# Expert rows weighted in their slots and added by accumulating scatters: a graph layer with 16 experts

## The chip, the cores and the metric

The program runs on one core of a Trainium2 chip. The metric is the device time of the whole program in microseconds (us). The engines are named as in the profile: PE (matrix multiply, with PEld its weight load), DVE (vector), ACT (scalar), POOL (GpSimd) and SP, which here only issues DMAs. PE, DVE, ACT, POOL and SP each run their own instruction stream; semaphores tie them together.

## The reference

The input x has 3125 rows of 256 numbers, with 50000 edges. The layer adds to x a graph network over the edges and an attention-like mixing term, and then a block of experts. Only the experts matter here:

```python
    xn2 = _layernorm(x)
    gate_logits = xn2 @ gate_w + gate_b
    topk_vals, topk_idx = jax.lax.top_k(gate_logits, 2)
    topk_w = softmax(topk_vals)
    # of 16 experts: relu(xn2 @ w1[e] + b1[e]) @ w2[e] + b2[e], 256 -> 512 -> 256
    y = xn2 + sum over the two chosen experts of topk_w * expert_out
    x = x + _layernorm(y) * gamma + beta
```

The reference computes all 16 experts for each row and picks two. The kernel computes only the two chosen ones.

## The kernel before

Row number p * 25 + t of the 3125 rows lies in partition p (125 of them) of tile t (25 tiles, in 5 groups of 5). After the graph network and the mixing term (the first 1020 us or so) the program has four stages.

**Second pass** (`second_pass`, five groups). The rows are normalised into `xn2` in SBUF (L1478), and POOL stores each group to `xn2_rows` in DRAM with one DMA (`rows_out`, L715). The gate's products and the two best experts of each row follow. Meanwhile SP loads the 16 experts' weights into the buffer `big` (L550).

**Routing** (L1497 to L1559, nearly all on DVE). ACT takes the exponential of the score difference (L1032). DVE waits for the stores of `xn2_rows` (L1500), because the next buffers overwrite `xn2`, counts the rows of each expert (L1502 to L1508), hands the counts to PE (L2016 to L2018), and gives each of the 6250 (row, choice) pairs a slot. Slots come in 64 tiles of 128, and all slots of a tile have one expert, so no row stands twice in a tile. Three large comparisons (L1533, L1536, L1538) and a run of matmuls (L2025) turn this into `tok_gather` (which row a slot reads) and `tok_scatter` (where its result goes). The softmax weights are finished by three small steps (L1543 to L1545). SP loads `b2_x`, a 2 MB broadcast, and gamma and beta at the end of this stage (L569 to L571).

**Expert loop** (64 tiles n). POOL gathers 128 rows of `xn2_rows` with an indirect DMA (L731), up to four tiles ahead. PE transposes them (L2038), DVE copies the transposed rows out of PSUM (L1569) and fetches the expert's first matrix (L1567), PE multiplies (L2049), ACT applies bias and relu (L1045), PE multiplies again (L2060), DVE adds the bias into one of two `y_rows` buffers (L1576), and POOL scatters them with an indirect DMA to `moe_rows` (L740). A row's first choice goes to row r of `moe_rows` and its second to N + r, so scatters touch different rows, and two may be under way. The buffer is written again when the scatter of two tiles before has landed (`y_out`). POOL's own order is: gather n + 4, wait for y of tile n, scatter n. For 25 of the tiles it then adds beta to one tile of x (L745).

```python
            for n in range(NT):
                if n + 4 < NT:
                    gather_tokens(n + 4)
                pool.wait_ge(s.y_ok, n + 1)
                pool.indirect_dma_start(moe_rows, ...)
```

**Final stage** (five groups g). Once all scatters have landed (L574), SP issues six loads per group (L579): first choices, second choices and the rows themselves, each in two parts by partitions (112 and 13). DVE forms first choice times weight plus row (L1625), then second choice times weight plus that (L1628), and the moments (L1631, L1634). ACT takes the root (L1061), DVE the reciprocal (L1611), ACT normalises (L1064). POOL multiplies all 25 tiles by gamma (L749) and adds x to those tiles of a group that are not in `VECTOR_ADDS` (L752); DVE adds the others (`residual`, L1618). DVE's order is: moments of group g, reciprocal of g - 1, additions of g - 2. SP stores each group (L585).

## Time and profile before

| what | us |
|---|---|
| median of 3 runs | 1478.68 |
| lowest and highest run | 1476.43, 1479.61 |
| the profiled execution | 1474.45 |
| its span, first to last instruction | 1472.80 |

The rows below come from the profiled execution, with times from the start of its span. The span is 1.65 us shorter than that execution's own time, and that execution is 4.23 us under the median. Busy time is time in which an engine worked; DMA-issuing, waiting and branching are not counted, except that the DMAs that POOL issues (L715, L731, L740) stand in the profile as work of POOL. The granted TensorE clock is 0.89 of full speed over the span.

### The profile page before, as it was taken

What the parts mean: (1) busy time and instruction counts of PE and PEld (TensorE: products, weight loads), DVE (VectorE), ACT (ScalarE), POOL (GpSimd) and SP (SyncE); (2) the same over time, 40 slices, a digit from 0 to 9 for tenths busy, and PEclk for the clock granted to TensorE, in tenths of its full rate; (3) what the DMA queues carried; (4) which work ended last, traced back from release to release, by engine and by line L of the source; (5) the groups of instructions that cost most, each with busy time, mean ns of one, the idle gap of its engine ahead of it and who ended that gap; (6) DMA issues with size and microseconds to landing.
All of it is one profiled execution on the core that took longest, in us unless ns stands there. A gap on an engine that the chain in (4) does not pass through costs nothing.

```text
span 1472.8 us, 24547 instructions
## 1 busy us (share of the span) xinstructions
PE 1134.1 (77%) x6668; PEld 795.6 (54%) x6669; DVE 912.7 (62%) x2128; ACT 528.6 (36%) x1408; POOL 870.9 (59%) x968
## 2 busy tenths in 40 slices
PE   6799969899757777878778777877982699999900
PEld 4575533344334444545445445545872699999800
DVE  7599989999935555555555555654457334433366
ACT  3567656777313222322222222322330133322312
POOL 5362249999866676666766766662002377755426
PEclk9899979999878998898899889988995899999955
DMA  5000000000032222223222233324660322222292
GB/s 156 18 25 15 15 12 1 0 0 0 25 97 86 90 89 87 91 86 93 86 86 90 90 116 120 117 86 67 204 209 18 111 68 71 71 68 71 61 255 93
DMA packets 50219, 115.78 MB, mean 79 GB/s; under 512 B 11113, under 2 KB 24783, under 8 KB 50040
## 3 DMA queue, kind: packets, MB, share of 16 engines
q0 software_dynamic: 26832, 74.54, 17.2%
q1 hardware_dynamic: 23336, 40.64, 9.1%
q8 instruction: 23, 0.38, 0.1%
q14 instruction: 28, 0.23, 0.0%
HBM read 97.15 MB, written 17.99 MB: 78 GB/s over the span
## 4 chain that ended last, share of the span: by engine, by line
PE 45%; issue 16%; DVE 13%; another core or an unknown queue 10%; POOL 5%; DMA 3%; ACT 3%; DVEq 3%; SPq 1%; POOLq 0%; ACTq 0%
PE bank L1798 11%; PE bank L2049 8%; PE bank L2060 8%; POOL big L647 3%; PE bank L1743 2%; DVE node_buf L1260 2%; DVE big L1187 2%; PE bank L1858 2%; PE bank L1963 2%; PE bank L1850 2%; PE bank L1760 2%; PE bank L1669 1%; DVE big L1213 1%; PE bank L1827 1%
## 5 line engine op out<-in xcount | busy, mean ns | idle before, releaser
L706 POOL DMA_INDIRECT big<-msg_rows,const x416 | 424.7, 1021 | 189.7 <-issue 100.4
L1260 DVE TENSOR_TENSOR node_buf<-node_buf,bank 125x256 f32 x416 | 174.3, 419 | 273.4 <-PE bank L1798 112.3
L1798 PE MATMUL bank<-big 128*128 128x256 f32 x832 | 261.6, 444 | 70.7 <-DVE node_buf L1260 51.5
L1798 PEld LDWEIGHTS bank<-big 128*128 128x128 f32 x832 | 164.6, 217 | 125.5 <-DVE node_buf L1260 65.1
L951 ACT ACTIVATE big<-bank 128x500 f32<-128x500 f32 (+1 forms) x208 | 110.2, 570 | 261.8 <-remote 183.0
L1187 DVE TENSOR_SCALAR big<-bank,big 125x416 bf16<-125x416 f16 x400 | 179.5, 475 | 0.0
L691 POOL TENSOR_TENSOR big<-big 125x512 f32<-125x512 f32 x125 | 142.2, 1174 | 10.5 <-PE bank L1743 9.2
L1045 ACT ACTIVATE mid<-bank,const 128x128 f32<-128x128 f32 x256 | 73.0, 368 | 207.5 <-PE bank L2049 191.6
L647 POOL TENSOR_TENSOR big<-big 125x256 f32<-125x256 f32 (+1 forms) x100 | 55.4, 554 | 112.4 <-ACT big L772 106.5
L2060 PE MATMUL bank<-big,mid 128*128 x512 | 121.0, 380 | 0.0
L1669 PE MATMUL bank<-big 125*128 125x416 bf16 x400 | 102.0, 346 | 21.8 <-DVE big L1187 11.7
L740 POOL DMA_INDIRECT moe_rows<-mid,const x64 | 71.7, 1121 | 76.8 <-DVE mid L1576 73.6
L2060 PEld LDWEIGHTS bank<-big,mid 128*128 128x128 f32 x512 | 92.4, 190 | 10.0 <-issue 0.2
L1669 PEld LDWEIGHTS bank<-big 125*128 125x128 f16 x400 | 36.4, 98 | 88.3 <-DVE big L1187 38.9
L1576 DVE TENSOR_TENSOR mid<-bank,node_buf 128x256 f32<-128x256 f32 x64 | 27.2, 424 | 91.5 <-PE bank L2060 78.7
L1850 PE MATMUL bank<-big,const 96*128 96x250 bf16 (+1 forms) x416 | 66.4, 286 | 19.3 <-issue 11.8
L1700 PE MATMUL bank<-mid,big 128*125 128x384 f32 x200 | 79.4, 522 | 1.8 <-DVE big L1106 1.8
L731 POOL DMA_INDIRECT mid<-xn_rows,const x64 | 63.0, 984 | 28.0 <-issue 11.6
L789 ACT ACTIVATE big<-big 125x128 f16<-125x128 f16 x170 | 78.7, 482 | 1.0
L1186 DVE TENSOR_SCALAR big<-bank,big 125x128 f16<-125x128 f16 x230 | 74.9, 326 | 0.0
L1858 PE MATMUL bank<-big 128*32 128x250 f32 (+1 forms) x832 | 71.6, 411 | 0.6 <-issue 0.3
L784 ACT ACTIVATE big<-const,big 125x128 f16<-125x128 f16 x170 | 63.9, 395 | 14.2 <-ACT big L789 9.4
(304 smaller groups left out, 2018.2 us busy)
## 6 DMA issues: line engine op xcount, KB each, us to landing
big<-L_ffn_w SPq DMA_DIRECT2D x32, 512.0 KB
big<-msg_rows,const POOLq DMA_INDIRECT x416
big<-moe_rows SPq DMA_DIRECT2D x10, 560.0 KB
msg_rows<-big SPq DMA_DIRECT2D x25, 125.0 KB
xn_rows<-mid POOLq DMA_DIRECT2D x5, 625.0 KB, 5.6
x_buf<-x SPq DMA_DIRECT2D x5, 560.0 KB
big<-xn_rows SPq DMA_DIRECT2D x5, 560.0 KB
out<-big SPq DMA_DIRECT2D x5, 560.0 KB
```

What stands on the lines that cost most here:

```text
L647: chain.add(pool.tensor_tensor(part[:, :, 0:w], part[:, :, 0:w], part[:, :, w:2 * w], ALU.add))
L691: pool.tensor_tensor(pairs[:, h, :].rearrange("p (d i) -> p d i", i=DH), k[:, h, 0:DH].unsqueeze(1).broadcast_to([P, 16, DH]), windows(k[: ...
L706: pool.indirect_dma_start(msgs[n % (2 * GB)], None, msg_rows, bass.IndirectOffsetOnAxis(edge_idx[:, n:n + 1], 0)).then_inc(msgs_in[n % (2 ...
L951: act.activation(q_pairs[:, c % 2, 2 * b:2 * b + 2, 0:P * tiles], bview(2 + b, 2, P * tiles), ACT.Square).then_inc(s.q_pairs_ok, 1)
L1187: dve.tensor_scalar(hot_q, iota_ps[0:P, :], col(slot_q), col(pow_loc), ALU.is_equal, ALU.mult).then_inc(s.col_hot_ok, 1)
L1260: dve.tensor_tensor(rows, rows, agg_ps[2 * half + j][0:P, :], ALU.add).then_inc(s.agg_add, 1)
L1669: mm(sort_ps, hot_d, hot_q, skip_group_check=True, **group).then_inc(s.col_mm, 1)
L1798: mm(agg_ps[k % 4], hot_src[:, turn, k, :], msgs[slot], start=True, stop=True, skip_group_check=True).then_inc(s.agg_mm, 1)
L1850: last = mm(bview(2 + b, 2, w)[:, h % 2, :], sel[0:96, c, :], qT[:, g, w * h:w * h + w], start=True, stop=True, skip_group_check=True)
L1858: last = mm(bank[g][32 * h:32 * h + 32, 0:P * tiles], kv[:, g, c, 32 * h:32 * h + 32], q_pairs[:, c % 2, h, 0:P * tiles], start=False, sto ...
L2049: last = mm(bview(2 + j % 2, 4, 128)[:, f, :], w1_turn[j % 2][:, FF * k + 128 * f:FF * k + 128 * f + 128], tokT[:, j % 2, k, :], start=k = ...
L2060: last = mm(bank[6 + j % 2][:, 0:D], hidT[:, j % 2, c, :], w[:, D * c:D * c + D], start=c == 0, stop=c == 3)
```

## The change

The softmax weights of a row travel with the row. `xn2_rows` gets two more columns, 256 and 257, and SP stores the weights of all 3125 rows into them with one DMA of 8-byte pieces, as soon as the weights are there. For that, the three small weight steps move from behind L1538 to behind L1508, and POOL waits for this store (`weight_in`) ahead of its first gather. `rows_out` stores each group twice: into the 256 first columns of `xn2_rows`, and into a new array `sum_rows`. A gather then brings 258 numbers per slot. DVE picks the slot's weight out of the two with one small instruction per tile (`slot_weight`; `not_second` is 2 in slots of a first choice, so that the minimum takes the larger weight there). ACT multiplies y by it (`scale_tile`, behind the relu of the next tile). POOL's scatter adds to `sum_rows` instead of writing: both choices of a row now go to the same place, in different tiles, so each scatter waits until the one before it has landed. The gather waits for `tokT_ok` instead of `tokT_mm`, since the weights are read out of `tok_rows` after the transposes.

In the final stage two of the three loads of a group are gone, and so are L1625 and L1628. One more addition of x per group goes from POOL to DVE. Several semaphores are merged to make room; what waits for what stays as it was there. The diff, without the semaphores' renaming:

```diff
-VECTOR_ADDS = (3, 4)
+VECTOR_ADDS = (1, 3, 4)
...
-        out_row = c.take([NT])
+        not_second = c.take([NT])
...
-        tok_rows = m.take([4, D])
+        tok_rows = m.take([4, D + 2])
+        slot_weight = m.take([NT])
...
-        pick1 = m.take([T, D], parts=P)
-        own = m.take([T, D], parts=P)
...
-        xn2_rows = nc.dram_tensor("xn2_rows", (N, D), F32).ap()
-        moe_rows = nc.dram_tensor("moe_rows", (2 * N + 2 * SLOT, D), F32).ap()
+        xn2_rows = nc.dram_tensor("xn2_rows", (N, D + 2), F32).ap()
+        sum_rows = nc.dram_tensor("sum_rows", (N + 2 * SLOT, D), F32).ap()
...
+            sp.wait_ge(s.weight_ok, 1)
+            sp.dma_start(tiled(xn2_rows)[:, :, D:D + 2], weight).then_inc(s.weight_in, 16)
             sp.wait_ge(s.route_mm, 3)
-            sp.dma_start(b2_x, ffn_b2.partition_broadcast(128)).then_inc(s.late_in, 16)
...
+            sp.dma_start(b2_x, ffn_b2.partition_broadcast(128)).then_inc(s.broadcast_in, 16)
...
-                for view, dram in ((pick0, moe_rows[0:N]), (pick1, moe_rows[N:2 * N]), (own, xn2_rows)):
-                    for lo, hi in ((0, 112), (112, P)):
-                        sp.dma_start(view[lo:hi, rows, :], tiled(dram)[lo:hi, rows, :]).then_inc(fin_in[g], 16)
+                for lo, hi in ((0, 112), (112, P)):
+                    sp.dma_start(pick0[lo:hi, rows, :], tiled(sum_rows[0:N])[lo:hi, rows, :]).then_inc(rows_in[g], 16)
...
-                pool.dma_start(tiled(xn2_rows)[:, bass.ds(g * G, G), :], xn2[:, turn, :, :]).then_inc(xn2_out[turn], 16)
+                pool.dma_start(tiled(xn2_rows)[:, bass.ds(g * G, G), 0:D], xn2[:, turn, :, :]).then_inc(xn2_out[turn], 16)
+                pool.dma_start(tiled(sum_rows[0:N])[:, bass.ds(g * G, G), :], xn2[:, turn, :, :]).then_inc(xn2_out[turn], 16)
...
-            pool.wait_ge(xn2_out[0], 16 * 3)
-            pool.wait_ge(xn2_out[1], 16 * 2)
+            pool.wait_ge(xn2_out[0], 32 * 3)
+            pool.wait_ge(xn2_out[1], 32 * 2)
+            pool.wait_ge(s.weight_in, 16)
             pool.wait_ge(s.tok_ok, 1)
             pool.wait_ge(s.route_mm, 3)
...
-                    pool.wait_ge(s.tokT_mm, n - 3)
+                    pool.wait_ge(s.tokT_ok, n - 3)
...
                     gather_tokens(n + 4)
-                pool.wait_ge(s.y_ok, n + 1)
-                pool.indirect_dma_start(moe_rows, bass.IndirectOffsetOnAxis(tok_scatter[:, n:n + 1], 0),
-                                        y_rows[:, n % 2, :], None).then_inc(y_out[n % 2], 16)
+                pool.wait_ge(s.y_scaled, n + 1)
+                if n:
+                    pool.wait_ge(y_out[(n - 1) % 2], 16 * ((n - 1) // 2 + 1))
+                pool.indirect_dma_start(sum_rows, bass.IndirectOffsetOnAxis(tok_scatter[:, n:n + 1], 0),
+                                        y_rows[:, n % 2, :], None, compute_op=ALU.add).then_inc(y_out[n % 2], 16)
...
+            def scale_tile(n, turn):
+                act.wait_ge(s.tokT_ok, n + 1)
+                act.wait_ge(s.y_ok, n + 1)
+                act.activation(y_rows[:, turn, :], y_rows[:, turn, :], ACT.Copy,
+                               scale=slot_weight[:, bass.ds(n, 1)]).then_inc(s.y_scaled, 1)
+
...
                     relu_tile(i, j, e[j])
+                    if not (at(i, (0,)) and j == 0):
+                        scale_tile(i * 4 + j - 1, (j + 1) % 2)
...
+            scale_tile(NT - 1, 1)
...
-                    act.activation(pick0[:, t, :], pick1[:, t, :], ACT.Identity, scale=rstd[:, t:t + 1],
+                    act.activation(pick0[:, t, :], pick0[:, t, :], ACT.Identity, scale=rstd[:, t:t + 1],
...
-            dve.wait_ge(xn2_out[0], 16 * 3)
-            dve.wait_ge(xn2_out[1], 16 * 2)
+            dve.wait_ge(xn2_out[0], 32 * 3)
+            dve.wait_ge(xn2_out[1], 32 * 2)
...
             dve.tensor_tensor(count_x[:, 1:NX], last_slot[:, 1:NX], last_slot[:, 0:NX - 1], ALU.subtract).then_inc(s.route_rows_ok, 1)
+            dve.wait_ge(s.act_route_ok, 2)
+            step(dve.tensor_scalar(weight[:, :, 0:1], weight[:, :, 1:2], 1.0, None, ALU.add))
+            step(dve.reciprocal(weight[:, :, 0:1], weight[:, :, 0:1]))
+            dve.tensor_tensor(weight[:, :, 1:2], weight[:, :, 1:2], weight[:, :, 0:1], ALU.mult).then_inc(s.weight_ok, 1)
             dve.wait_ge(s.route_rows_ok, 2)
...
-            dve.wait_ge(s.act_route_ok, 2)
-            step(dve.tensor_scalar(weight[:, :, 0:1], weight[:, :, 1:2], 1.0, None, ALU.add))
-            step(dve.reciprocal(weight[:, :, 0:1], weight[:, :, 0:1]))
-            chain.add(dve.tensor_tensor(weight[:, :, 1:2], weight[:, :, 1:2], weight[:, :, 0:1], ALU.mult))
...
-            step(dve.scalar_tensor_tensor(out_row, picks, float(N), unused, ALU.mult, ALU.add))
-            dve.scalar_tensor_tensor(tok_scatter, ids, float(MID - N), out_row, ALU.add, ALU.add).then_inc(s.tok_ok, 1)
+            dve.tensor_scalar(not_second, picks, 2.0, 2.0, ALU.is_lt, ALU.mult)
+            dve.scalar_tensor_tensor(tok_scatter, ids, float(MID), unused, ALU.add, ALU.add).then_inc(s.tok_ok, 1)
...
                 dve.wait_ge(s.tokT_mm, n + 1)
+                dve.scalar_tensor_tensor(slot_weight[:, bass.ds(n, 1)], tok_rows[:, j % 4, D + 1:D + 2], not_second[:, bass.ds(n, 1)],
+                                         tok_rows[:, j % 4, D:D + 1], ALU.add, ALU.min)
                 dve.tensor_copy(tokT[:, j % 2, :, :], bview(j % 2, 2, 128)).then_inc(s.tokT_ok, 1)
...
-                dve.wait_ge(fin_in[g], 6 * 16)
+                dve.wait_ge(rows_in[g], 64)
                 for t in tiles:
-                    last = dve.scalar_tensor_tensor(pick0[:, t, :], pick0[:, t, :], weight[:, t, 0:1], own[:, t, :], ALU.mult, ALU.add)
-                step(last)
-                for t in tiles:
-                    last = dve.scalar_tensor_tensor(pick1[:, t, :], pick1[:, t, :], weight[:, t, 1:2], pick0[:, t, :], ALU.mult, ALU.add)
-                step(last)
-                for t in tiles:
-                    last = dve.bn_stats(stats[:, t, :], pick1[:, t, :])
+                    last = dve.bn_stats(stats[:, t, :], pick0[:, t, :])
                 step(last)
```

## Rows read from the trace of the kernel before

**Rows 1.** Busy time by stretch: us, PE, PEld, DVE, ACT, POOL, granted clock, DMA share, GB/s.
```profile
1200.00:1230.00 30.00, 30.00 (x212) 28.36 (x211) 11.97 (x24) 9.12 (x32) 23.90 (x25) 1.00 0.22 70
1398.00:1424.00 26.00, 0.00 (x0) 0.00 (x0) 13.56 (x44) 1.25 (x3) 0.20 (x1) 0.55 0.95 253
1424.00:1472.00 48.00, 0.00 (x0) 0.00 (x0) 35.57 (x77) 12.65 (x28) 31.49 (x40) 0.50 0.47 132
```

**Rows 2.** Chain that ended last, in order of time, expert loop: start us, us, what.
```profile
1198.20 1.73 PE bank L2060 x8
...
1201.93 1.73 PE bank L2060 x8
...
1396.40 2.41 DMA moe_rows<-mid,const
```

**Rows 3.** Timeline of the final stage: start us, us, instruction.
```profile
1398.88 1.58 SPq L579 DMA_DIRECT2D big<-moe_rows  x4
...
1408.57 2.07 DVE L1625 SCALAR_TENSOR_TENSOR big<-big,const 125x256 f32<-125x256 f32 x5 [12.45 <-DMA big<-xn_rows]
...
1423.80 0.97 POOL L749 TENSOR_TENSOR big<-big,node_buf 125x256 f32<-125x256 f32 x1 [26.43 <-ACT big L1064]
...
1467.35 1.26 DVE L1618 TENSOR_TENSOR big<-big,x_buf 125x256 f32<-125x256 f32 x2 [4.25 <-POOL big L749]
```

**Rows 4.** Chain that ended last, in order of time, routing stage.
```profile
1112.60 1.00 DVE mid L1502
...
1115.89 0.18 DVE const L1508
...
1117.45 0.24 DVE const L1513 x2
...
1146.32 1.45 POOL mid L731
```

**Rows 5.** Groups by line, final stage: busy us, mean ns, idle before.
```profile
L749 POOL TENSOR_TENSOR big<-big,node_buf 125x256 f32<-125x256 f32 x25 | 20.8, 842 | 37.8 <-ACT big L1064 37.8
L1628 DVE SCALAR_TENSOR_TENSOR big<-big,const 125x256 f32<-125x256 f32 x25 | 16.0, 705 | 0.2
...
L752 POOL TENSOR_TENSOR big<-big,x_buf 125x256 f32<-125x256 f32 x15 | 11.5, 764 | 1.2
L1631 DVE BATCH_NORM_STATS2 const<-big 125x6 f32<-125x256 f32 x25 | 8.7, 412 | 0.2
```

**Rows 6.** Timeline of the expert loop around one scatter.
```profile
1199.16 0.97 POOL L731 DMA_INDIRECT mid<-xn_rows,const  x1 [0.16 <-issue]
...
1200.18 0.42 DVE L1576 TENSOR_TENSOR mid<-bank,node_buf 128x256 f32<-128x256 f32 x1 [1.52 <-PE bank L2060]
...
1200.88 1.19 POOL L740 DMA_INDIRECT moe_rows<-mid,const  x1 [0.75 <-DVE mid L1576]
...
1202.01 1.14 ACT L1045 ACTIVATE mid<-bank,const 128x128 f32<-128x128 f32 x4 [2.64 <-issue]
1202.09 0.73 POOL L745 TENSOR_TENSOR x_buf<-x_buf,node_buf 125x256 f32<-125x256 f32 x1
```

**Rows 7.** Source view of L715, the store of normalised rows.
```profile
L715 POOL DMA_DIRECT2D xn_rows<-mid x5: 522/522/607, 1043.8 to 1105.7; - x5
...
DMA to landing us min/median/max: 4.2/5.6/6.0
```

**Rows 8.** Timeline of the routing stage.
```profile
1143.19 0.32 DVE L1544 RECIPROCAL const<-const 125x25 f32<-125x25 f32 x1
```

**Rows 9.** DMA view of 101 to 104 us, one message store: 40 slices in tenths; packets.
```profile
DMA  0000000000000000231334242233233321100000
...
DMA packets 130, 0.13 MB, mean 43 GB/s; under 512 B 5, under 2 KB 130, under 8 KB 130
```

**Rows 10.** Timeline of the SP queue at that store.
```profile
101.46 5.26 SPq L544 DMA_DIRECT2D msg_rows<-big  x2
```

**Rows 11.** DMA view of 1198 to 1202 us: 40 slices in tenths.
```profile
DMA  0000000099640000000000000000987864000000
```

More of the change, by code:

```diff
@@ L95, in __init__ @@
     def __init__(self, sem):
-        self.x_in = sem("x_in")
         self.edges_in = sem("edges_in")
@@ L101, in __init__ @@
         self.proj_in = sem("proj_in")
-        self.extra_in = sem("extra_in")
-        self.bias_zero = sem("bias_zero")
+        self.broadcast_in = sem("broadcast_in")
         self.bias_in = sem("bias_in")
@@ L218, in __init__ @@
         self.y_ok = sem("y_ok")
+        self.weight_ok = sem("weight_ok")
+        self.weight_in = sem("weight_in")
+        self.y_scaled = sem("y_scaled")
         self.beta_ok = sem("beta_ok")
@@ L484, in program @@
         y_out = [sem(f"y_out{k}") for k in range(2)]
-        fin_in = [sem(f"fin_in{g}") for g in range(T // G)]
+        rows_in = [sem(f"rows_in{g}") for g in range(T // G)]
         block = ctx.enter_context(nc.Block())
@@ L535, in _ @@
             for g in range(1, T // G):
-                sp.wait_ge(s.x_in, 32 * g)
+                sp.wait_ge(rows_in[g - 1], 32)
                 load_x(g)
             for view, dram in EXTRA:
-                sp.dma_start(view, dram).then_inc(s.extra_in, 16)
+                sp.dma_start(view, dram).then_inc(s.broadcast_in, 16)
             with sp.Fori(0, T // G) as g:
@@ L567, in _ @@
                 load_expert(e)
+            sp.wait_ge(s.weight_ok, 1)
+            sp.dma_start(tiled(xn2_rows)[:, :, D:D + 2], weight).then_inc(s.weight_in, 16)
             sp.wait_ge(s.route_mm, 3)
-            sp.dma_start(b2_x, ffn_b2.partition_broadcast(128)).then_inc(s.late_in, 16)
-            sp.dma_start(gamma_bc, gamma.partition_broadcast(P)).then_inc(s.late_in, 16)
-            sp.dma_start(beta_bc, beta.partition_broadcast(P)).then_inc(s.late_in, 16)
+            sp.dma_start(b2_x, ffn_b2.partition_broadcast(128)).then_inc(s.broadcast_in, 16)
+            sp.dma_start(gamma_bc, gamma.partition_broadcast(P)).then_inc(s.broadcast_in, 16)
+            sp.dma_start(beta_bc, beta.partition_broadcast(P)).then_inc(s.broadcast_in, 16)
             for k in range(2):
@@ L1077, in moments @@
                     if t % G == 0:
-                        dve.wait_ge(s.x_in, 32 * (t // G + 1))
+                        dve.wait_ge(rows_in[t // G], 32)
                     last = dve.bn_stats(stats[:, t, :], x_sb[:, t, :])
@@ L1120, in encode @@
                 step(dve.tensor_scalar(neg_val, val_dst, -1.0, None, ALU.mult))
-            dve.memset(bias_bc[0:96, :], 0.0).then_inc(s.bias_zero, 1)
+            chain.add(dve.memset(bias_bc[0:96, :], 0.0))
             moments(0, G)
@@ L1473, in second_pass @@
                     dve.wait_ge(s.xn2T_mm, g * G - G)
-                    dve.wait_ge(xn2_out[turn], (g - turn) * 8)
+                    dve.wait_ge(xn2_out[turn], (g - turn) * 16)
                 for j in range(G):
@@ L1594, in _ @@
             take_in(0, 1, e[1])
-            dve.wait_ge(s.late_in, 48)
+            dve.wait_ge(s.broadcast_in, 96)
             four_tiles(0)
```

11 lines of the change are left out of this document (5 added, 6 removed).

## The prediction

> **What bounds the kernel now.** I read the busy time by stretch first, since the change touches three stages with different limits. In the expert loop PE is busy 30.00 of 30 us while DVE has 11.97 and POOL 23.90 [rows 1]: the loop goes at PE's pace. The chain gives that pace, one tile from one L2060 to the next, 1201.93 - 1198.20 = 3.73 us [rows 2]. The final stage begins when the last scatter has landed, 1396.40 + 2.41 = 1398.81 [rows 2], and lasts to the span's end at 1472.80, so 74.0 us. In its first 26 us the DMAs are busy 0.95 of the time at 253 GB/s, and POOL works 0.20 us; in the next 48 us DVE is busy 35.57 and POOL 31.49 [rows 1]. So loads bound it first, then DVE: the first group's six loads reach L1625 only at 1408.57, and POOL's first gamma comes at 1423.80 [rows 3]. The routing stage is a chain of DVE steps that ends when POOL issues the first gather at 1146.32 [rows 4].
>
> **The change, part by part.**
>
> *Final stage.* Two of three loads per group go, 6.4 of 9.6 MB. Today six loads (1.92 MB, 7.6 us at 253 GB/s) take 1408.57 - 1398.88 = 9.7 us, so 2.1 us are latency. One group of 0.64 MB then takes 2.5 + 2.1 = 4.6 us, and the others follow 2.5 us apart. L1628 goes, 16.0 us of DVE time [rows 5], and its twin L1625, of about the same size. What is late next is worked out from the landing of the last scatter: group 0 lands at 4.6; its moments take 5 x 0.35 (8.7 / 25 of L1631 [rows 5]) plus about 0.45, so 6.8; but DVE does the moments of group 1 (landed 7.1, done 9.3) ahead of the reciprocal of group 0, so ACT starts at 9.7 and POOL at 10.3. From there POOL is the bound: 25 gammas at 0.842 and, with one addition per group moved to DVE, 10 additions at 0.764 [rows 5], together 21.05 + 7.64 = 28.7 us, to 39.0. DVE has some 4 us of work per group against POOL's 5.7, and ACT about 3, so both stay beside POOL. The tail is today's: the last L1618 ends at 1467.35 + 1.26, some 0.6 behind POOL, and 4.2 us before the span's end. The sum is 43.8 against 74.0: a gain of **30.2 us**. If POOL's operations all took what the first did under DVE's load, 0.97 for a gamma [rows 3], the gain is 27.0; if all took 0.73, as L745 once did [rows 6], 33.4.
>
> *Double store of the normalised rows.* The last store is issued at 1105.7 and the quickest landed in 4.2 us [rows 7], so near 1109.9; DVE needs it at 1112.60 [rows 4], 2.7 us later. Now two transfers go. The second adds 2.5 us (0.64 MB at 253 GB/s) to 4.2; the first is cut into 625 pieces of 1 KB where there were 125 of 5 KB, and its issue of 0.52 us may take up to five times that, 2.6. The landing falls between 1112.4 and 1116.2, and DVE's wait grows by 0 to 3.6 us. I take **1.4**, below the middle, as other issues of 128 pieces take 0.97 [rows 6] even with indices. The earlier groups have some 15 us each, so they hide theirs.
>
> *Moved weight steps.* Three steps, the longest 0.32 [rows 8], under 0.96 in all, come to stand between L1508 (ends 1116.07) and L1510. DVE then waits for PE's counts until 1117.45 [rows 4], 1.4 us with one small step in it, so they cost nothing; without that cover it would be 0.9.
>
> *Weight store, a new wait.* SP stores 3125 pieces of 8 bytes; POOL waits for them ahead of its first gather, and everything in the loop is behind that. SP has nothing else to do until L569, which may start late behind it; its data are needed only by the first L1576, some 16 us after the first gather. The nearest row is a message store from the same 125 partitions: 125 packets of 1 KB with 5 small ones, which are completions, so 5 DMA engines, busy in 19 slices of 0.075 us, 1.43 us [rows 9]: 25 packets per engine, 57 ns each. It began 0.74 us after its issue [rows 10]. So 625 pieces per engine take 35.6 us. Issue: 1112.60 + 1.4 + 3.5 (L1502 to L1508) + 0.9 = 1118.4; landed 1118.4 + 0.74 + 35.6 + an estimated 0.4 = 1155.2. The gather is due at 1146.32: **8.9 us late**, the 1.4 included. Spread over 16 engines it would be hidden (1.4 left); at twice the time per piece, another 35.6 late. I take the row's rate, as a packet of 1 KB should not be quicker than one of 8 bytes. The Trainium skill speaks against this: by "DMA: Bandwidth & Descriptors", section "Specifications", pieces under 512 bytes make the DMA read, modify and write. No row shows small pieces stored to DRAM, and the sum by it is that of the second rival.
>
> *Scale and slot weight.* ACT's new instruction per tile covers twice the columns of one L1045 (1.14 / 4), so at most 0.57 us; ACT is idle 2.64 us there [rows 6]. It stands behind the relu of the next tile, so that is not delayed; the scatter comes 0.55 later, which the pace doesn't feel. DVE's 64 small instructions, 0.32 at most, stand before the copy that PE waits for, while PE is in 1.73 us of L2060 [rows 2]: nothing; uncovered, 20 us. Gathers of 258 numbers run four tiles ahead: nothing.
>
> *Accumulating scatters in series.* No row shows one. Period of the series: issue to landing, plus a wake-up of about 0.1. A plain scatter takes 2.41 [rows 2], which is the lower end, with 0.97 of issue in it; inside the loop the issue is 1.19 [rows 6], so 2.6. An accumulate also reads its destination. The upper end is a whole gather ahead of a whole scatter: a gather issued at 1199.16 [rows 6] moves its data from 1200.8 to 1201.4 [rows 11], with landing 2.5, so 2.5 + 2.41 = 4.9. Nearest is the plain scatter, with the same issue and write; I add one burst of reading, 0.6 [rows 11], and 0.2 for a longer issue on POOL: 3.4 in the loop, a period of 3.5 against PE's 3.73. POOL's own sum also fits: idle 0.75 us ahead of its scatter in a tile with a beta addition of 0.73 [rows 6], and it gathers while the scatter is under way. So **0** in the loop. At its end the last two tiles' L2060 follow each other without L2049, 1.73 apart, and the series shows: the scatter before the last goes at 1396.40 - 1.73 + 0.55 = 1395.2, the last at 1398.4, landing at 1401.6 (3.2 each, with the short issue), **2.8 us** later than now.
>
> *Sum.* -30.2 + 8.9 + 2.8 = **-18.5 us**. From the profiled execution's 1474.45 that is 1456.0; that execution is 4.23 below the median of 1478.68, from which it is **1460.2**.
>
> **The rivals.** *First, the series becomes the bound; slower.* If issue to landing passes 3.6, POOL, not PE, sets the loop's pace, 64 times over; DVE then waits for `y_rows` and PE for DVE. At 3.9 (period 4.02) the 18.5 us are used up, since 18.5 / 64 = 0.29. At the upper end, period 5.0, it costs 64 x 1.27 = 81 us and twice 1.7 at the end: 1545. Halfway between, at a period of 4.5, 1510. For it: POOL's issue may take longer, with a third access per row to prepare, and read and write may follow each other row by row. Against: scatter bursts are only 0.4 us long [rows 11], so even doubled work per row adds little. The Trainium skill, "DMA: Bandwidth & Descriptors", "Rules for kernel authors", says that an accumulate reads its destination and writes it later with nothing held in between; it gives no duration, and no row shows one. Chance 0.30.
>
> *Second, small pieces are slow; slower.* At 114 ns per piece the weight store lands 35.6 us later, and all of it is on the path: 1496. It decides from 57 + 18.5 / 625 = 87 ns on. For it speaks only the rule named above. Chance 0.08.
>
> *Third, the weight store is hidden*, because it spreads over more engines or goes faster: 7.5 us less, 1453. Against it are the 5 completions [rows 9]. Chance 0.10.
>
> **How the numbers follow.** The forecast has 0.48; its own range is 1455 to 1475: the final stage's bounds are -3 to +3, those of the double store -1 to +2, and a loop period of up to 3.9 would add 64 x 0.17 = 11. A strip of 0.04 lies between the forecast and the first rival, with a period near 4.02 and no difference. A measurement of this kernel tells 0.2% from no change, 3 us. Faster: 0.48 + 0.10 = 0.58; same 0.04; slower 0.30 + 0.08 = 0.38. The range goes from 1449, the third rival with the quickest final stage, to 1512, and so leaves out half of the first rival, 0.15, and little else.
>
> **What would show it.** Right: PE still busy 30 of 30 us in the loop with L2060 3.73 apart; POOL's idle time ahead of its scatter ended by ACT's scaling; the first gather near 1155, its wait ended by the weight store; from the last landing to the end some 44 us with POOL nearly without gaps from 10 us on. Wrong: L2060 4 us apart or more with POOL waiting for `sum_rows`; a first gather before 1149 or after 1165; a long issue of the scatter on POOL, over 1.7 us; in the last stage DVE or loads ending POOL's waits.

## The result, and the profile after

The changed kernel takes 1523.76 us (median of 10 runs, 1519.39 to 1528.45) against 1479.09 for the kernel before, run 10 times beside it: 1.0317 times as long, with a 95% interval of [1.0295, 1.034]. It is slower by 45 us where 18.5 us less were forecast, and the time lies above the range.

The profiled execution after took 1524.98 us, with a span of 1523.3. The spans differ by 50.5 us and the medians by 44.7, since the profiled execution before lies 4.6 us under its median here and the one after 1.2 over it. Its three stages against those of the kernel before (spans from one profiled execution each):

| us | before | after | difference | forecast |
|---|---|---|---|---|
| start of the span to the first gather | 1146.3 | 1154.3 | +8.0 | +8.9 |
| of it, from the first store of normalised rows on | 102.5 | 107.8 | +5.3 | +8.9 |
| first gather to the last landing | 252.5 | 326.8 | +74.3 | +2.8 |
| last landing to the end | 74.0 | 42.2 | -31.8 | -30.2 |
| span | 1472.8 | 1523.3 | +50.5 | -18.5 |

2.7 of the first 8.0 us lie ahead of the second pass, which the change doesn't touch: the first store is issued at 1043.8 us before [rows 7] and at 1046.5 after. In the profiles of this study that moment lies anywhere from 1041.7 to 1058.4, so stages are compared by their lengths.

**The loop.** Busy time by stretch, as in [rows 1] (the loop, then the final stage in two parts):

```profile
1200.00:1230.00 30.00, 24.71 (x163) 21.82 (x161) 11.91 (x25) 9.40 (x30) 19.37 (x16) 1.00 0.33 53
...
1481.00:1493.00 12.00, 0.00 (x0) 0.00 (x0) 6.57 (x31) 2.38 (x6) 1.25 (x2) 0.50 0.91 235
1493.00:1523.30 30.30, 0.00 (x0) 0.00 (x0) 18.24 (x46) 11.52 (x25) 24.81 (x34) 0.50 0.38 119
```

PE was busy 30.00 of 30 us in the loop and is now busy 24.71, and the DMAs move less per second (53 GB/s for 70): no engine in this row is busy all the time, and the DMA share is 0.33. Such a loop waits for something, and the source view of the scatter, L744, says for what:

```profile
L744 POOL DMA_INDIRECT sum_rows<-mid,const x64: 1562/1826/1902, 1172.7 to 1477.4; - x64
its engine sat idle before it (us, times) until:
  DMA sum_rows<-mid,const: 91.7, 58
...
who waited for it (us, times):
  DVE mid L1590: 128.7, 59
```

In 58 of 64 tiles POOL's wait ended with the landing of the scatter before. DVE's bias addition (L1590, formerly L1576) waited for landings too, 128.7 us in all, since `y_rows` has two buffers and a late scatter frees them late. PE's waits, however, ended elsewhere. The source view of the gathers, L733, names who waited for them, and under it stands the same row of L731 in the kernel before:

```profile
L733 POOL DMA_INDIRECT mid<-xn_rows,const x64: 942/989/1462, 1154.3 to 1455.5; - x64
...
who waited for it (us, times):
  PE bank L2046: 56.4, 55
```

```profile
L731 POOL DMA_INDIRECT mid<-xn_rows,const x64: 942/974/1447, 1146.3 to 1381.5; - x64
...
  PE bank L2038: 10.1, 2
```

PE is idle for 47.5 us between the first scatter and its own last work, and 46.7 of them end with the landing of gathered rows (the rest of the 56.4 lies ahead of that). The timeline shows how a late scatter comes to delay a gather:

```profile
1249.71 1.83 POOL L744 DMA_INDIRECT sum_rows<-mid,const  x1 [1.07 <-issue]
1251.01 1.30 POOL L749 TENSOR_TENSOR x_buf<-x_buf,node_buf 125x256 f32<-125x256 f32 x1
...
1252.48 0.99 POOL L733 DMA_INDIRECT mid<-xn_rows,const  x1 [0.17 <-issue]
...
1255.31 0.44 PE L2046 MATMUL bank<-const,mid 128*128 128x128 f32 x2 [0.82 <-DMA mid<-xn_rows,const]
```

POOL works in its own order, so the gather stands behind a scatter that waited. It is the 22nd gather, and the 22nd tile is the one that PE transposes at 1255.31: PE has used up the rows gathered ahead and takes the next ones as they land. A longer lead of the gathers was not tried; the period of the series, which is told next, has no gather in it.

The chain that ended last shows one step of the series (start, us, what):

```profile
1249.71 3.99 DMA sum_rows<-mid,const
1253.70 0.02 issue
1253.72 0.02 POOLq L743
1253.74 0.77 issue
1254.51 4.08 DMA sum_rows<-mid,const
```

A scatter is issued at 1249.71 and has landed 3.99 us later; L743, POOL's wait, is over at 1253.74; and only 0.77 us after that the next scatter starts. The period is 1254.51 - 1249.71 = 4.80, and 4.84 in the mean over tiles 9 to 59, where L2060 came every 3.73 [rows 2]. Times 64, the 1.11 more are 71 of the 74.3 us.

**The start.** The timeline of the routing stage:

```profile
1108.53 1.68 POOL L715 DMA_DIRECT2D xn_rows<-mid  x1 [11.56 <-DVE mid L1491]
...
1110.21 0.55 POOL L716 DMA_DIRECT2D sum_rows<-mid  x1
...
1121.01 0.99 DVE L1515 TENSOR_TENSOR mid<-const 125x800 f32<-125x800 f32 x1 [5.66 <-DMA sum_rows<-mid]
...
1124.40 0.17 DVE L1523 TENSOR_SCALAR const<-const 125x25 f32<-125x25 f32 x1
...
1125.17 0.95 SPq L568 DMA_DIRECT2D xn_rows<-const  x1
...
1154.32 1.42 POOL L733 DMA_INDIRECT mid<-xn_rows,const  x1 [9.78 <-DVE const L1571]
```

DVE's count (L1515, formerly L1502) waited 5.66 us for the second store. The weight store (L568) is issued at 1125.17; the first gather at 1154.32 was released by DVE's L1571, the slot numbers, as before. The weight store had long landed, as the DMA view of 1126 to 1134 us shows (40 slices of 0.2 us):

```profile
DMA  0000444445555565565555565556565652000000
...
DMA packets 3130, 0.03 MB, mean 3 GB/s; under 512 B 3130, under 2 KB 3130, under 8 KB 3130
```

From the first packet to the last, 1126.76 to 1132.70, its 3125 pieces of 8 bytes take 5.94 us. Counted as in the prediction, by the five packets beyond the 3125 as the completions of five engines, that is 9.5 ns per piece on each.

**The final stage** went as forecast:

```profile
1481.17 4.07 SPq L579 DMA_DIRECT2D big<-sum_rows  x10
...
1491.67 0.72 POOL L753 TENSOR_TENSOR big<-big,node_buf 125x256 f32<-125x256 f32 x1 [12.69 <-ACT big L1077]
```

POOL's first multiplication by gamma comes 10.5 us after the first load (10.3 after the landing was forecast; it was 24.9 in [rows 3]), POOL is busy 24.81 of the last 30.3 us, and the span ends 42.2 us after the landing (43.8 forecast).

### The profile page after: what moved, and what is told of

Its sections match the earlier page's. It is cut to its first block, busy times and chain, and to the rows that moved or that the text cites. A ratio compares the mean times of both kernels' runs of the same rounds, so it can differ in the third digit from the quotient of the medians.

```text
span 1523.3 us, 24862 instructions
## 1 busy us (share of the span) xinstructions
PE 1162.3 (76%) x6668; PEld 806.3 (53%) x6669; DVE 907.7 (60%) x2147; ACT 557.4 (37%) x1472; POOL 911.6 (60%) x968
## 4 chain that ended last, share of the span: by engine, by line
PE 28%; DMA 19%; issue 17%; another core or an unknown queue 11%; DVE 11%; POOL 6%; ACT 3%; DVEq 2%; SPq 1%; POOLq 0%; ACTq 0%
DMA sum_rows<-mid,const 16%; PE bank L1806 10%; POOL big L647 3%; DVE node_buf L1273 2%; PE bank L1751 2%; PE bank L1858 2%; PE bank L1866 2%; DVE big L1200 2%; PE bank L1971 2%; PE bank L1768 2%; PE bank L1677 1%; DVE big L1226 1%; DVEq L1273 1%; DMA x_buf<-x 1%
## 5 line engine op out<-in xcount | busy, mean ns | idle before, releaser
L1806 PE MATMUL bank<-big 128*128 128x256 f32 x832 | 267.7, 452 | 57.9 <-DVE node_buf L1273 49.6
L1806 PEld LDWEIGHTS bank<-big 128*128 128x128 f32 x832 | 168.9, 223 | 115.6 <-DVE node_buf L1273 67.4
L744 POOL DMA_INDIRECT sum_rows<-mid,const x64 | 113.1, 1768 | 110.5 <-DMA sum_rows<-mid,const 91.7
L647 POOL TENSOR_TENSOR big<-big 125x256 f32<-125x256 f32 (+1 forms) x100 | 55.4, 554 | 111.7 <-ACT big L776 105.7
L1590 DVE TENSOR_TENSOR mid<-bank,node_buf 128x256 f32<-128x256 f32 x64 | 27.1, 424 | 135.1 <-DMA sum_rows<-mid,const 128.7
L1056 ACT ACTIVATE mid<-mid 128x256 f32<-128x256 f32 x64 | 32.6, 509 | 190.4 <-DVE mid L1590 190.4
L1858 PE MATMUL bank<-big,const 96*128 96x250 bf16 (+1 forms) x416 | 69.9, 297 | 22.9 <-issue 11.7
L733 POOL DMA_INDIRECT mid<-xn_rows,const x64 | 64.4, 1006 | 27.4 <-issue 13.9
L937 ACT ACTIVATE big<-bank 96x1000 bf16<-96x1000 bf16 (+1 forms) x26 | 25.1, 967 | 142.4 <-remote 120.3
```

The costliest lines, as they stand in the source:

```text
L647: chain.add(pool.tensor_tensor(part[:, :, 0:w], part[:, :, 0:w], part[:, :, w:2 * w], ALU.add))
L744: pool.indirect_dma_start(sum_rows, bass.IndirectOffsetOnAxis(tok_scatter[:, n:n + 1], 0), y_rows[:, n % 2, :], None, compute_op=ALU.add). ...
L1806: mm(agg_ps[k % 4], hot_src[:, turn, k, :], msgs[slot], start=True, stop=True, skip_group_check=True).then_inc(s.agg_mm, 1)
L1858: last = mm(bview(2 + b, 2, w)[:, h % 2, :], sel[0:96, c, :], qT[:, g, w * h:w * h + w], start=True, stop=True, skip_group_check=True)
```

## The experiments

Each kernel ran beside the kernel before on the same chip; ratios are to that, and below 1 is faster. A *start* here is the time from the first store of normalised rows to the first gather, a *period* the mean from scatter to scatter over tiles 9 to 59, and *final* the time from the first load of the final stage to the span's end, each of one profiled execution. The kernel before has a start of 102.5, a period of 3.73 and a final stage of 73.9; the changed kernel 107.8, 4.84 and 42.1.

| run | what | ratio [95%] | start | period | final |
|---|---|---|---|---|---|
| e1_plain_series | series of plain scatters | 0.9831 [0.9807, 0.9856] | 108.5 | 3.75 | 42.1 |
| e2_add_free | adding scatters, no series | 0.9879 [0.9847, 0.9911] | 107.9 | 3.84 | 42.7 |
| e3_plain_free | plain, no series | 0.9826 [0.9799, 0.9853] | 108.0 | 3.75 | 42.1 |
| e4_one_store | second store left out | 1.0293 [1.0263, 1.0324] | 106.3 | 4.88 | 42.7 |
| e5_pitch | another row pitch | 1.0325 [1.0306, 1.0343] | 107.9 | 4.84 | 42.2 |
| e6_half_columns | half of each row added | 1.01 [1.008, 1.0121] | 108.2 | 4.29 | 42.3 |
| e7_wait_order | two waits exchanged | 1.0052 [1.0035, 1.007] | 108.3 | 4.15 | 42.2 |
| v1_slot_sum | another version | 0.9916 [0.99, 0.9933] | 106.6 | 3.75 | 55.4 |
| v2_wide_rows | v1, store uncut | 0.9888 [0.987, 0.9905] | 102.3 | 3.79 | 54.1 |
| v3_three_operands | v2, other additions | 0.9897 [0.988, 0.9913] | 102.3 | 3.79 | 55.4 |

### The addition or the series? Three kernels

e1_plain_series: the scatter writes instead of adding, and still waits for the one before. A row keeps only what was written last, so the sums are left out.

```diff
-                                        y_rows[:, n % 2, :], None, compute_op=ALU.add).then_inc(y_out[n % 2], 16)
+                                        y_rows[:, n % 2, :], None).then_inc(y_out[n % 2], 16)
```

> The scatter writes instead of adding; it still waits until the one before it has landed. A row then keeps only what was written last, so the sums are left out. Theory A (the series is too slow because an accumulating scatter takes longer to issue and to land): a plain scatter lands some 2.6 us after its issue begins and POOL needs some 0.6 us to go on, 3.2 to 3.3 per tile, under PE's 3.73; the loop returns to 3.73 us per tile and the time falls by 64 x 1.1, to about 1452 us. Theory B (any series has this cost, because of the waits themselves): the period stays above 4.3 us, the time above 1490. Theory C (POOL has too much work per tile): the issue falls from 1.80 to 1.19 us, so the period falls by about 0.6 only, to 4.2, the time to about 1485.

e2_add_free: the scatters add, each choice to rows of its own, and don't wait for each other. The final sum leaves the second choices out.

```diff
-        sum_rows = nc.dram_tensor("sum_rows", (N + 2 * SLOT, D), F32).ap()
+        sum_rows = nc.dram_tensor("sum_rows", (2 * N + 2 * SLOT, D), F32).ap()
...
-                if n:
-                    pool.wait_ge(y_out[(n - 1) % 2], 16 * ((n - 1) // 2 + 1))
```

> The scatter still adds, but first and second choices go to different rows, as in the kernel before, so the wait for the scatter before is gone. The second choices are left out of the final sum. Theory A: POOL's own work per tile is 1.8 + 1.0 + some 0.6 of gaps, 3.4 us, so tiles without a beta addition go at PE's 3.73; the 25 tiles with one (1.3 us more) may need 4.7; the time falls to between 1452 (hidden) and 1477. Theory B: the same as A. Theory C: the period stays near 4.8 and the time within 10 us of 1524.

e3_plain_free: both edits together; the second choices are left out here too.

> Neither adding nor series: plain scatters to different rows, everything else as in the changed kernel. The second choices are left out of the final sum. Theories A, B and C: 3.73 us per tile, about 1450 us, that is the time before plus about 8 us of later first gather, less about 32 us in the final stage. If the time stays above 1500, none of them holds, and the longer gathers, the scaling on ACT or the slot weight on DVE are the cause.

Measured: 1460.96, 1467.16 and 1458.58 us beside 1487.06. Theory A held. The series alone costs nothing that can be told: e1 and e3 have the same period, PE is busy 30.00 of 30 us in both, and POOL's idle time ahead of the scatter is ended by ACT's scaling, not by landings. The source view of e1's scatter:

```profile
L744 POOL DMA_INDIRECT sum_rows<-mid,const x64: 969/989/1417, 1182.8 to 1418.3; - x64
...
  ACT mid L1056: 79.6, 58
...
  DMA sum_rows<-mid,const: 3.5, 2
```

The addition without the series costs 0.1 us per tile (3.84 against 3.75), and only where POOL also adds beta: the period is 4.05 over tiles 8 to 33, and 3.66 from there to tile 59. POOL's work is longer: its 64 scatter instructions take 1624 ns in the mean, plain ones 1014 (e2 and e3, groups by line), and a beta addition behind them 1.41 us in the median where it takes 0.74 in e3:

```profile
L742 POOL DMA_INDIRECT sum_rows<-mid,const x64 | 104.0, 1624 | 48.9 <-ACT mid L1054 39.4 <-issue 9.4
```

```profile
L742 POOL DMA_INDIRECT sum_rows<-mid,const x64 | 64.9, 1014 | 85.6 <-ACT mid L1054 81.2 <-issue 4.4
```

So each by itself is cheap, and the two together cost 1.1 us per tile: the series lays the whole length of an adding scatter, with all that stands between two of them, on the path.

### What in the adding scatter is long? Half of the columns

e6_half_columns adds only 128 of the 256 columns, to an array of half the width; the rest of the result is left out.

```diff
+        sum_half = nc.dram_tensor("sum_half", (N + 2 * SLOT, D // 2), F32).ap()
...
-                pool.indirect_dma_start(sum_rows, bass.IndirectOffsetOnAxis(tok_scatter[:, n:n + 1], 0),
-                                        y_rows[:, n % 2, :], None, compute_op=ALU.add).then_inc(y_out[n % 2], 16)
+                pool.indirect_dma_start(sum_half, bass.IndirectOffsetOnAxis(tok_scatter[:, n:n + 1], 0),
+                                        y_rows[:, n % 2, 0:D // 2], None, compute_op=ALU.add).then_inc(y_out[n % 2], 16)
```

> Series and adding as in the changed kernel, but each scatter adds only the first 128 of a row's 256 numbers, to an array of its own; the expert sums are left out of the result. Theory that bytes count: the issue on POOL stays at 1.8 us, the burst of packets shrinks from 1.24 us to about 0.7, the period from 4.84 to about 4.4 us, the time by 25 to 30 us, to a ratio near 1.013. Theory that rows count, not bytes: the burst keeps over 1.0 us, the period stays above 4.7 and the ratio above 1.025.

Measured: 1491.36 us, ratio 1.01, period 4.29. The chain in the drain, after PE's last work, where nothing else disturbs the series:

```profile
1425.36 3.21 DMA sum_half<-mid,const
...
1428.60 0.02 POOLq L744
1428.61 0.73 issue
1429.34 3.23 DMA sum_half<-mid,const
```

Issue to landing is 3.21 here and 3.67 to 3.78 for whole rows, at the same issue of 1.56. The difference lies in the transfer. In the packet records 128 packets of 512 bytes take 65 ns each in the median and pass in 0.74 us; of 1 KB, 102 ns and 1.24 us. Plain scatters go as 32 packets of 4 KB and pass in 0.4 to 0.5 us, as the first burst of [rows 11] does. The view of the changed kernel's last but one scatter, 1475 to 1477 us in slices of 0.05, where the 16 packets under 512 B are completions:

```profile
DMA  0999359896976869999936221000000000000000
...
DMA packets 144, 0.13 MB, mean 66 GB/s; under 512 B 16, under 2 KB 144, under 8 KB 144
```

So an adding scatter goes row by row, in four times the packets, and its burst shortens with its bytes, to 0.6 with half of them: the theory that bytes count held. With half the bytes the series still binds in 35 of 64 tiles: 1.56 of issue and 0.77 of restart are untouched.

### The restart: the order of two waits

In the chain above 0.77 us pass between the end of POOL's wait and the scatter's start. The chain at the end of e1 has both cases in one kernel: the scatter before the last waits for ACT and starts 0.27 us after it, the last waits for a landing and starts 0.77 us after that.

```profile
1414.30 0.52 ACT mid L1056
1414.81 0.27 issue
1415.08 2.44 DMA sum_rows<-mid,const
...
1417.54 0.02 POOLq L743
1417.56 0.72 issue
1418.29 2.41 DMA sum_rows<-mid,const
```

e7_wait_order exchanges the two waits of the changed kernel and does nothing else.

```diff
-                pool.wait_ge(s.y_scaled, n + 1)
                 if n:
                     pool.wait_ge(y_out[(n - 1) % 2], 16 * ((n - 1) // 2 + 1))
+                pool.wait_ge(s.y_scaled, n + 1)
```

> The changed kernel with POOL's two waits ahead of a scatter exchanged: first for the landing of the scatter before, then for ACT's scaling. In the changed kernel the scatter starts 0.71 to 0.82 us after the landing; where ACT's scaling came last (the series of plain scatters) it started 0.28 us after it. Theory (the 0.8 is what a restart after the landing of POOL's own DMA takes, wherever the wait stands): restart stays at 0.7 to 0.8, period 4.84, ratio to before near 1.032. Rival (it is the price of the wait that stands directly ahead of the DMA): the wait for ACT is met long before, so the scatter starts 0.3 us after the landing, period near 4.35, 64 x 0.5 = 31 us less, ratio near 1.011.

Measured: 1482.61 us beside 1475.79, ratio 1.0052. The rival held, and with more than its figure: from the first gather to the first load of the final stage it is 284.5 us, where the changed kernel has 326.8 and the kernel before 252.6. Of the 74.3 us that this stage lost, 42 go with the order of two lines. The chain of e7 in the drain:

```profile
1418.73 3.82 DMA sum_rows<-mid,const
1422.55 0.27 issue
1422.82 3.65 DMA sum_rows<-mid,const
```

The restart is 0.27 in place of 0.71 to 0.82, and the row of POOLq is gone from the chain. In both kernels L743, the second wait written, is an instruction of its own in POOL's queue, while the first written has none. It goes with the DMA instruction: the semaphore that stands as a condition at L744 in the trace of the changed kernel stands at L743 in that of e7. Where the separate wait ends last (the changed kernel), 0.71 to 0.82 us pass before the scatter starts. Where the wait that the DMA carries ends last (e7, and e1's loop, in which ACT's scaling was the late one), 0.27 or 0.28 are enough. In the loop the issue is shorter too, 1593 ns in the median against 1826; why was not tried. The period falls to 4.15, not to 3.73: issue, transfer and the short restart still add up to 3.9 to 4.1 in the drain, more than PE's 3.73, and the kernel stays 0.5% slower than before.

### The start: two stores, or pieces of 1 KB?

e4_one_store leaves the second store out. `sum_rows` is filled long before from x instead, so that the result lacks the normalised rows in the sum.

```diff
+            sp.dma_start(tiled(sum_rows[0:N]), x_sb).then_inc(s.weight_in, 16)
...
-                pool.dma_start(tiled(sum_rows[0:N])[:, bass.ds(g * G, G), :], xn2[:, turn, :, :]).then_inc(xn2_out[turn], 16)
```

> The second store of each group is left out; instead the input x is written to the array of sums once, early, so the normalised rows are left out of the sums. Theory: the second store is what DVE waits for ahead of L1515 (5.7 us) and what makes the second pass end some 2.7 us later; the first gather comes at 1146 to 1148 us instead of 1154, and the time falls by 5 to 8 us, to about 1517. Rival: the store in pieces of 1 KB is the cause; then the wait stays at 3 us or more and the time falls by under 3 us.

Measured: 1530.33 us, ratio 1.0293. The interval overlaps the changed kernel's, so the start is what tells, 106.3 for 107.8. The rival held. The single store, cut into pieces of 1 KB because a row of `xn2_rows` is now 1032 bytes long, lands 10.3 us after its issue at the quickest, where the uncut one took 4.2 [rows 7], and DVE still waits 3.52 us for it:

```profile
1124.11 0.99 DVE L1516 TENSOR_TENSOR mid<-const 125x800 f32<-125x800 f32 x1 [3.52 <-DMA xn_rows<-mid]
```

So of the 5.66 us the cut makes 3.5 and the second store 2.1.

e5_pitch widens a row to 1152 bytes, to see whether the odd pitch makes the pieces slow.

```diff
-        xn2_rows = nc.dram_tensor("xn2_rows", (N, D + 2), F32).ap()
+        xn2_rows = nc.dram_tensor("xn2_rows", (N, D + 32), F32).ap()
```

> Rows of the array of normalised rows lie 1152 bytes apart instead of 1032 (288 numbers; the 30 idle ones are filled once, early, and gathers bring them along). Theory: the odd pitch makes the store of normalised rows slow; DVE's wait ahead of L1515 falls from 5.7 us to under 2 and the time by about 4 us, ratio to the kernel before about 1.029 where the changed kernel has 1.032. Rival: pieces of 1 KB are slow at any pitch; the wait stays over 4 us.

Measured: 1525.14 us, ratio 1.0325, the same start of 107.9, and DVE waits 5.1 us. The rival held: between 1032 and 1152 bytes the pitch makes no difference. That the cutting does is shown by v2_wide_rows below.

### A version without the addition in DRAM

v1_slot_sum keeps the weights in the slots, and gets rid of the series and of the second store: DVE forms the normalised row plus twice the weighted y in the slot, the two choices of a row go to rows of their own by plain scatters, and the final stage loads both and adds them. (The sum is twice the wanted one; the normalisation takes that out.) The core of its diff:

```diff
+                dve.scalar_tensor_tensor(y_rows[:, j % 2, :], y_rows[:, j % 2, :], slot_weight[:, bass.ds(n, 1)], tok_rows[:, j % 4, 0:D],
+                                         ALU.mult, ALU.add).then_inc(s.y_scaled, 1)
...
-                                        y_rows[:, n % 2, :], None, compute_op=ALU.add).then_inc(y_out[n % 2], 16)
+                                        y_rows[:, n % 2, :], None).then_inc(y_out[n % 2], 16)
...
+                for t in tiles:
+                    last = dve.tensor_tensor(pick0[:, t, :], pick0[:, t, :], pick1[:, t, :], ALU.add)
+                step(last)
```

> A version without adding scatters: DVE forms weight times y plus the gathered row itself in the slot (with both weights doubled, so that the two slots of a row sum to twice the wanted row, which the normalisation takes out), plain scatters go to different rows without a series, the second store is gone, and the final stage loads two arrays and adds them on DVE. Expected: the loop at PE's 3.73 us per tile; DVE waits about 3.5 us for the store, as in the run with one store; from the last landing to the end about 46 us instead of 74, POOL being the bound from the first group on; about 24 us less than the kernel before, ratio 0.984.

Measured: 1464.01 us beside 1477.27, ratio 0.9916: faster than both kernels, but some 11 us short of what was expected. The loop is back at PE's pace, 3.75. The final stage is the miss, 55.4 us for the 46 expected. The timeline of its additions:

```profile
1412.34 1.76 DVE L1635 TENSOR_TENSOR big<-big 125x256 f32<-125x256 f32 x5 [10.30 <-DMA big<-sum_rows]
...
1425.41 4.40 DVE L1635 TENSOR_TENSOR big<-big 125x256 f32<-125x256 f32 x5
```

Five additions take 1.76 us while POOL is idle and 4.40 once POOL multiplies by gamma and adds x, and DVE's work of a group, 8.3 us, sets the pace. The Trainium skill has this in "SBUF — State Buffer", section "Who interferes with whom": a DVE instruction with two inputs in SBUF contends with a GpSimd instruction that reads SBUF. The trace agrees, with 0.35 against 0.88 us for one addition, while the moments (L1638), with one input, take 1.73 us for five in both stretches.

v2_wide_rows gives the rows in SBUF the width of the rows in DRAM, so that the store is uncut again.

```diff
-        xn2 = m.take([2, G, D], parts=P)
+        xn2 = m.take([2, G, D + 2], parts=P)
...
-                pool.dma_start(tiled(xn2_rows)[:, bass.ds(g * G, G), 0:D], xn2[:, turn, :, :]).then_inc(xn2_out[turn], 16)
+                pool.dma_start(tiled(xn2_rows)[:, bass.ds(g * G, G), :], xn2[:, turn, :, :]).then_inc(xn2_out[turn], 16)
```

> The version with the sum in the slot and one store, but the buffer of normalised rows in SBUF is as wide as a row of xn2_rows (258 numbers, the last two zero), so that the store is one piece of 5160 bytes per partition again. Theory (the wait ahead of the first count comes from cutting the store into 1 KB pieces): issue back from 1.65 to about 0.55 us, landing near the 4.2 to 6 of the kernel before, DVE's 3.49 us wait for the store gone, first gather 3.5 us earlier, ratio to before near 0.989 (0.9916 for the version with the cut store). Rival (the place in DRAM, a pitch of 1032 bytes, is what is slow): wait stays at 3 us or more, ratio near 0.9915.

Measured: 1468.47 us beside 1483.77, ratio 0.9888. The source view of its store is that of the kernel before again:

```profile
L717 POOL DMA_DIRECT2D xn_rows<-mid x5: 522/524/607, 1058.4 to 1120.3; - x5
...
DMA to landing us min/median/max: 4.2/5.9/6.1
```

Issue and landing are back, and the start is 102.3. The ratios' intervals of v1 and v2 overlap, so it is the start, 4.2 us shorter, that shows the gain. Of all kernels that compute the whole layer this has the lowest ratio, though the intervals of v1 and v3 overlap its own.

v3_three_operands puts a scalar form in place of the final additions.

```diff
-                    last = dve.tensor_tensor(pick0[:, t, :], pick0[:, t, :], pick1[:, t, :], ALU.add)
+                    last = dve.scalar_tensor_tensor(pick0[:, t, :], pick0[:, t, :], 1.0, pick1[:, t, :], ALU.mult, ALU.add)
```

> The same, with the five final additions of a group made by scalar_tensor_tensor (first choice times 1 plus second choice) in place of tensor_tensor. In the version with the sum in the slot five of these additions took 1.76 us with POOL idle and 4.40 us with POOL working, and DVE set the pace of the final stage with 8.32 us per group. Theory (DVE's plain two-operand form is slowed beside POOL's, the form with a scalar is not): 5 x 0.705 = 3.5 us per group, 0.9 less in four groups, the first group 1.8 us longer, so DVE's pace 7.4 us and the stage some 2 to 3 us shorter: ratio about 0.0015 to 0.002 below that of the other. Rival (both forms are slowed alike beside POOL): no shorter, or longer by 1.8 us through the first group: ratio the same or 0.001 above.

Measured: 1470.82 us, ratio 0.9897, final stage 55.4. The rival held in its first branch: both forms take the same time, alone and beside POOL. (v1, with the other form, has a final stage of 55.4 too.)

```profile
1425.29 1.77 DVE L1636 SCALAR_TENSOR_TENSOR big<-big 125x256 f32<-125x256 f32 x5 [10.21 <-DMA big<-sum_rows]
...
1438.41 4.40 DVE L1636 SCALAR_TENSOR_TENSOR big<-big 125x256 f32<-125x256 f32 x5
```

The 0.705 us of L1628 in [rows 5], from which this was costed, was itself a mean over free and contended stretches: single ones took 473 to 941 ns.

## Why the prediction was wrong

**Final stage: right.** -31.8 for -30.2, bound by POOL from 10.5 us on, with 25 gammas of 769 ns, between the 0.73 and the 0.97 of the bounds.

**Weight steps, scale and slot weight: right.** The three steps (L1523 to L1525) run while PE makes the counts. ACT's scaling takes 0.51 us, and with plain scatters (e1) the loop keeps PE's pace with all of it in place.

**Double store: mis-sized.** The step put the landing between 1112.4 and 1116.2, though the terms named there add up to 1114.5 at most (1109.9 + 2.5 + 2.1). On the same scale, 2.7 us taken off for the earlier stages, it landed at 1118.3 (1120.99), and DVE's wait is 5.66, not 1.4. The issue was within its bounds (1.68 of up to 2.6). What failed is that the landing was put at the 4.2 of an uncut store: cutting into pieces of 1 KB alone lengthens it to 10.3 (e4), and undoing the cut undoes that (v2). The second store adds 2.1, near the 2.5 that was put down for it.

**Weight store: wrong, and to the good.** "A packet of 1 KB should not be quicker than one of 8 bytes" was used as a price, 57 ns a piece; it is only an upper bound, and the pieces took 9.5. The store was done by 1133, and the first gather never waited for it: the mechanism of the third rival. The rule that was weighed there, in the Trainium skill, "DMA: Bandwidth & Descriptors", section "Specifications", has pieces under 512 bytes read, modified and written; whatever that costs is within the 9.5 ns here. That the start came out at +8.0 where +8.9 was forecast is luck: 2.7 of it lie ahead of the change, and the other 5.3 come from the double store, which was put at 1.4, while the 7.5 that the weight store was to add on top are not there.

**Accumulating scatters in series: this is the step that failed.** It was costed at 0 in the loop by a period of 3.5, made of three terms. Against the chain's 4.80:

| term | forecast | measured | by |
|---|---|---|---|
| issue on POOL in the loop | 1.4 | 1.83 | L744 |
| rest until the landing | 2.0 | 2.16 | 3.99 - 1.83 |
| from the landing to the next scatter | 0.1 | 0.81 | 1254.51 - 1253.70 |
| period | 3.5 | 4.80 | |

The transfer, over which most of the argument went, was nearly right. The issue was 0.4 short: 1.83 lies beyond the 1.7 that the text gave as a sign of being wrong. The wake-up, set at "about 0.1" with no row behind it, was 0.7 short and alone would have carried the period past the 4.02 that the text gave as the break-even. 0.1 is what SP needs after a landing (1398.81 to 1398.88). For POOL the rows held 0.28 (L1576 ends at 1200.60, L740 starts at 1200.88 [rows 6]), and that is what e7 restores; the other 0.5 come from which of two waits is the last, which no row of the kernel before could show, as its scatter has one wait of this kind.

**Gathers, put at nothing.** "Gathers of 258 numbers run four tiles ahead: nothing" was right of the 258 numbers (e1 has PE at 30.00 of 30 us with them). With the series they are not far enough ahead: each stands in POOL's queue behind a scatter that waits, and their landings end 46.7 of the 47.5 us that PE idles in the loop. POOL's sum had also taken 0.73 for a beta addition; behind an adding scatter it takes 1.31.

**First rival: it came true.** It named the series as the bound and DVE waiting for `y_rows`, and so the size: 64 x (4.84 - 3.73) = 71 us. Its last link, PE waiting for DVE, is not what the trace shows: PE waited for gathers. It put the long issue first among its reasons, and e2 shows that (1624 ns against 1014). Its time at a period of 4.84 would have been 1460.2 + 71 + some 3 at the end, about 1534, 10 us above the measured median. The chance given, 0.30, was too low for a case whose break-even stood 0.5 us above the forecast period, when the landing alone had bounds of 2.6 and 4.9; and the range, cut at a period of 4.5, left out exactly the half that happened.

**The tail** was forecast at 2.8 more than before through a period of 3.2 after PE's end. The period there was 4.5, from one scatter at 1472.93 to the last at 1477.42, and with the scatters that the series had left over the last landing came 13.5 us after PE's end where it was 3.2; that is part of the 74.3. In e1's drain a plain series has 2.44 of landing and 0.77 of restart, 3.2: the price that was given to the adding one.

What stays open: why the issue of an adding scatter is 1.83 us in the changed kernel's loop and 1.59 in e7's, and what POOL does in the 0.5 us between a separate wait and the DMA behind it.

## What to carry to other kernels

When a change puts transfers in series, the period is issue plus transfer plus restart, and each needs a row from the same engine and the same kind of wait. A margin of a few tenths of a microsecond in a loop of 64 tiles is worth less than an unpriced term. Of several waits ahead of a DMA, look in the chain for the one that has its own row in the queue, and let it not be the one that ends last: here the order of two lines was worth 39 us (1.0317 - 1.0052 of 1477). What stands behind a waiting instruction in the same queue waits too: ask of each wait that is added which transfers are issued behind it, as the gathers were here. Before two columns are put onto a row in DRAM, ask whether the stores of that row stay in one piece per partition, and widen the buffer they come from if not.

## What the runs showed of the hardware that was not expected

- An adding indirect scatter of 128 rows of 1 KB goes as 128 packets of 102 ns, in 1.24 us; a plain one as 32 packets of 4 KB. Its issue on POOL takes 1.56 us at the least, and 1.59 to 1.83 in the median with whole rows; a plain one's takes 0.97, and 0.99 to 1.18. From the end of the issue to the landing, in the drain, it is 2.1 to 2.2 for 1.44. The Trainium skill, "DMA: Bandwidth & Descriptors", "Rules for kernel authors", says that an accumulate reads its destination and writes it later; how much of the difference is that read is not shown.
- Of two waits ahead of a POOL DMA, the first written went with the DMA instruction and the second was an instruction of its own; the scatter started 0.27 us after the first kind and 0.71 to 0.82 after the second, and exchanging them took 42 us off the loop.
- A store of the same 0.64 MB from SBUF takes 0.52 us of issue and 4.2 us to land in pieces of 5 KB, 1.65 and 10.3 at the quickest in pieces of 1 KB. At a pitch of 1152 bytes in DRAM, in place of 1032, the issue of such a store beside a second one is the same 1.69.
- 3125 pieces of 8 bytes stored to DRAM by SP are through in 5.94 us, 9.5 ns a piece on each of five engines if the five completions count them.
- One DVE addition of two 125x256 operands takes 0.35 us alone and 0.88 beside POOL's, with or without a scalar in it.
